# Graph network, edge stage: half of the one-hots of 32 nodes made by POOL, behind its gathers

## The chip, the cores and the metric

The kernel runs on one core of a Trainium2 chip. A core has a matmul engine (PE, or TensorE), whose weight loads the profile lists apart as PEld, a vector engine (DVE, or VectorE), a scalar engine (ACT), a general engine (POOL, or GpSimd) and a queue engine (SP) that issues transfers. POOL also issues transfers, and each of its indirect transfers (a gather of rows by index) shows in the profile as an instruction of POOL. The metric is the device time of one execution, in microseconds (us). Before the change it is 605.97 us, the median of 3 runs (604.31 to 606.23).

## The reference, cut to what matters

Four graph layers run one after the other on 1250 nodes of 512 features. The fourth one has edge attributes, and is the one that the change touches:

```python
def _L3_gnn_ref(x, edge_index, edge_attr, W1, b1, W2, b2, gamma, beta):
    src, dst = (edge_index[0], edge_index[1])
    msg = jax.nn.relu(x[src] + edge_attr)                 # 21250 edges x 512
    agg = jax.ops.segment_sum(msg, dst, num_segments=x.shape[0])
    h = x + agg
    h = jax.nn.relu(h @ W1 + b1) @ W2 + b2
    h = x + h
    ...                                                   # batch norm over the nodes
```

All is float32. The edges come sorted by `dst`, so that the edges of a short run end in a narrow range of nodes.

## The kernel before, in words

The first three layers fill the time up to about 330 us. Their neighbourhood sums are dense matmuls with a matrix of edge counts; on the way POOL makes one-hots (`hot_lo`) and low parts of split float32 numbers. The third layer's result goes to HBM as `x3_dram`, from which the fourth layer gathers.

The fourth layer's edge stage works on 42 groups (`NG`) of 512 edges, each of four tiles (`TPG`) of 128 edges, with the edges of a tile on the 128 partitions. For group g:

- SP loads 1 MB of edge attributes into `ea[g % 9]` (`RING` = 9 buffers). From the tenth group on it first waits until group g - 9 has been scattered (`scat_done`).
- POOL issues four gathers, one for each tile r: 128 rows of 512 floats of `x3_dram` go into `xg[:, g % 3, r, :]` (`XRING` = 3 buffers). From the fourth group on each gather first waits until the tile of group g - 3 in its place has been added (`add_done`). This is `gather`, and in the stage POOL does nothing else.
- DVE adds the gathered tile to the attributes, four instructions of 128x512 (`add_rows`), and then makes the one-hots of the group's four tiles in one instruction (`hot_w`, 128 x 4 x 32): column w of tile r is 1 for an edge whose destination is node w of a window of 32 nodes. It counts up `win_ready`.
- ACT applies the relu to all four tiles in place, and counts up `relu_done`.
- PE scatters: four products of `hot_w` (the weights) with `ea`, each of which sums 128 edges into 32 nodes of a PSUM bank. The function `scatter` waits for `relu_done` and `win_ready`.
- For each pair of groups ACT copies the bank to `zn`, PE transposes it, and DVE adds the four windows to `x3T` (`add_pair`).

Behind the scatters run the two dense products of the layer, cut into seven chunks of nodes, each as soon as its nodes are complete (`pre_chunk`, `out_chunk` on PE, `hidden_chunk` on ACT, `add_chunk` on DVE). After the last group come the last chunk, the batch norm, the last layer norm and the store. No scheduler is involved: each engine's instructions stand in the order of the program, and semaphores alone join the engines. A wait holds up all that stands behind it on its engine.

Of the kernel before, what the change touches and what calls it, by code (L numbers as in the profile page):

```python
# [23 lines left out]
ALU = mybir.AluOpType  # L24
# [3 lines left out]
P = 128  # L28
# [7 lines left out]
TPG = 4  # L36
# [13 lines left out]
EW = 32  # L50
RING = 9
# [6 lines left out]
ACT_LOS = (2, 1, 2, 1)  # L58
NPAIR = NG // 2
LATE = 9  # L60
GROUP_CUTS = (8, 16, 22, 28, 34, 38, NG)
GNODES, SLACK = 30, 24
NODE_CUTS = [0] + [GNODES * g - SLACK for g in GROUP_CUTS[:-1]] + [N]
NCUT = len(NODE_CUTS) - 1
# [7 lines left out]
EPS = 1e-5  # L72
assert CS * (NCH - 1) + CH == N and NCODE <= 512 and NG == 2 + NT * HOTS and NG % 2 == 0 and NB * EW * 2 == P and not any(g % 2 for g in GROUP_CUTS)
assert BLOCK_SPAN * GE + 1 <= 4096 and BE < LAST < GE and (TPG * 2 + 3) * NG <= 512


def rows(j):
    return P if j < NT - 1 else TAIL


def gnn_kernel(nc, x, src, dst, edge_attr, w01, b01, w02, b02, w11, b11, w12, b12, w2, b2,
               w31, b31, w32, b32, gamma, beta, out, x3_dram):
    with ExitStack() as ctx:
# [8 lines left out]
        def at(name, shape, dtype, offset):  # L92
            return nc.alloc_sbuf_tensor_at(name, shape, dtype, offset=offset)

        def sb(name, shape, dtype):
            size = 2 if dtype in (BF16, F16) else 4
            n = 1
            for s in shape[1:]:
                n *= s
            return at(name, shape, dtype, place(n * size))  # L100

        def sem(name):
            return ctx.enter_context(nc.semaphore(name))
# [105 lines left out]
        relwT = sb("relwT", [P, TPG, NG], F32)  # L209
        srcT_i = sb("srcT_i", [P, TPG, NG], I32)  # L210
        idx4 = sb("idx4", [P, XRING, TPG], I32)
        iota_n = sb("iota_n", [P, N], F16)
        iota_c = sb("iota_c", [P, NCODE], F16)

        hot_w = at("hot_w", [P, RING, TPG, EW], F32, w11_at)
# [63 lines left out]
        xg_loaded = [[sem(f"xg_loaded{i}_{r}") for r in range(TPG)] for i in range(XRING)]  # L279
        idx_seen = sem("idx_seen")  # L280
        add_done, relu_done, win_ready = sem("add_done"), sem("relu_done"), sem("win_ready")
        scat_done, zn_ready, turn_done, win_added = sem("scat_done"), sem("zn_ready"), sem("turn_done"), sem("win_added")
        fix_x, fix_e, fix_msg, fix_done, fix_added = (sem("fix_x"), sem("fix_e"), sem("fix_msg"), sem("fix_done"), sem("fix_added"))
        fix_idx, win_cleared = sem("fix_idx"), sem("win_cleared")
# [27 lines left out]
        def at_chunk(q):  # L312

            return GROUP_CUTS[q] + (1 if NCUT - 3 <= q < NCUT - 1 else 3)

# [12 lines left out]
        def tile_rows(g, r):  # L328

            return LAST_P if g == NG - 1 and r >= 2 else P  # L330
# [4 lines left out]
        def chunk_ready(q):  # L335

            return 2 * GROUP_CUTS[q]

# [65 lines left out]
        def _(pool):  # L404
# [78 lines left out]
            def gather(g):  # L483
                slot = g % XRING
                for r in range(TPG):
                    if g >= XRING:
                        pool.wait_ge(add_done, TPG * (g - XRING) + r + 1)
                    n = max(tile_rows(g, r), 2)
                    pool.indirect_dma_start(out=xg[0:n, slot, r, :], out_offset=None, in_=x3_dram[:, :],  # L489
                                            in_offset=bass.IndirectOffsetOnAxis(ap=srcT_i[0:n, r, g:g + 1], axis=0)).then_inc(xg_loaded[slot][r], 16)  # L490

            for g in range(NG):
                gather(g)
# [3 lines left out]
        def _(act):  # L497
# [170 lines left out]

            for g in range(NG + LATE):
                if g < NG:  # L670
# [32 lines left out]
        def _(dve):  # L703
# [163 lines left out]
            with dve.If(irregular > 0):  # L867
# [4 lines left out]
                with dve.Fori(0, TPG * NG) as t:  # L872
                    dve.tensor_scalar(fixc_dst[:, :], iota_n[:, :], ends[:, bass.ds(t, 1)], None, ALU.is_equal)
                    for h in range(NT):
# [3 lines left out]
                        for q, (n0, n1) in enumerate(CUTS):  # L878
                            ins = dve.tensor_tensor(counts_x[0:rows(h), h, n0:n1], ps[0:rows(h), 4 + q, 0:n1 - n0],
                                                    counts_x[0:rows(h), h, n0:n1], ALU.add)  # L880
# [95 lines left out]
            with dve.If(irregular > 0):  # L976
                with dve.Fori(0, NG) as g:
                    for rr in range(TPG):
# [13 lines left out]
                        for cc in range(KC):  # L992
                            dve.wait_ge(fix_done, n * KC + cc + 1)
                            for q, (n0, n1) in enumerate(CUTS):
                                ins = dve.tensor_tensor(x3T[:, cc, n0:n1], ps[:, q, 0:n1 - n0], x3T[:, cc, n0:n1], ALU.add)
# [9 lines left out]
            def add_rows(g):  # L1005

                s, slot = g % RING, g % XRING
                dve.wait_ge(ea_loaded[s], 16 * (g // RING + 1) + 16 * (g == NG - 1))
                for r in range(TPG):
                    dve.wait_ge(xg_loaded[slot][r], 16 * (g // XRING + 1))  # L1010
                    n = tile_rows(g, r)
                    dve.tensor_tensor(ea[s][0:n, r, :], ea[s][0:n, r, :], xg[0:n, slot, r, :], ALU.add).then_inc(add_done, 1)  # L1012
                if g >= RING:
                    dve.wait_ge(scat_done, g - RING + 1)
                dve.tensor_tensor(hot_w[:, s, :, :], iota_n[:, 0:EW].unsqueeze(1).to_broadcast([P, TPG, EW]),
                                  relwT[:, :, g:g + 1].to_broadcast([P, TPG, EW]), ALU.is_equal).then_inc(win_ready, 1)

            def add_pair(m):

# [21 lines left out]

            for g in range(NG + LATE):
                if g < NG:
                    add_rows(g)
                for m in range(NPAIR):
                    if g == pair_at(m):
                        add_pair(m)
                for q in range(NCUT - 1):
                    if g in (at_chunk(q) + 5, at_chunk(q) + 7):
                        for cc in halves((g - at_chunk(q) - 5) // 2):  # L1050
                            add_chunk(q, cc)
# [57 lines left out]
        def _(pe):  # L1109
# [18 lines left out]
            for r in range(TPG):  # L1128
                at_k = (TPG + r) * NG
                ins = pe.transpose(ps[:, 5, at_k:at_k + NG], row["src"][:, r // 2 * BE + r % 2:(r // 2 + 1) * BE:2], ident[0:NG, 0:NG])  # L1130
# [25 lines left out]
            for j in range(NT):  # L1156
# [5 lines left out]
                for k in range(KC):  # L1162
                    g = HOTS * j + k + 2
                    count_group(g)
                    if g == FLAG_AT + 2:
# [3 lines left out]
                    ins = pe.matmul(ps[0:rows(j), 2 + j % 2, :], xT0[:, k, P * j:P * j + rows(j)], w01_s[:, k, :],  # L1169
                                    start=(k == 0), stop=(k == KC - 1))  # L1170
# [132 lines left out]
            with pe.If(irregular > 0):  # L1303
                pe.wait_ge(xT_evac, 3 * NT)
                pe.sem_inc(fix_added, 1)
                with pe.Fori(0, NG) as g:
                    for r in range(TPG):
                        n = g * TPG + r
                        pe.wait_ge(fix_msg, n * 2 + 2)
                        for cc in range(KC):  # L1310
                            pe.wait_ge(fix_added, n * KC + cc + 1)
                            for q, (n0, n1) in enumerate(CUTS):
                                ins = pe.matmul(ps[:, q, 0:n1 - n0], xg[:, 0, 0, P * cc:P * cc + P], fix_hot[:, n0:n1],
                                                start=True, stop=True)
# [6 lines left out]
            def scatter(g):  # L1321

                pe.wait_ge(relu_done, g + 1)
                pe.wait_ge(win_ready, g + 1)
                if g % 2 == 0 and g >= 4:
                    pe.wait_ge(zn_ready, g // 2 - 1)
                for r in range(2):
                    for b in range(NB):
                        at_w = EW * (g % 2 * NB + b)
                        ins = pe.matmul(ps[at_w:at_w + EW, 4 + g // 2 % 2, :], hot_w[:, g % RING, 2 * b + r, :], ea[g % RING][:, 2 * b + r, :],  # L1330
                                        start=(r == 0), stop=(r == 1))
                ins.then_inc(scat_done, 1)
# [32 lines left out]

            for g in range(NG + LATE):
                if g < NG:
                    scatter(g)
                if g % 2 == 0 and 2 <= g <= NG:
                    turn(g // 2 - 1)  # L1370
                for q in range(NCUT):
                    if g in (at_chunk(q), at_chunk(q) + 1):
                        for f in halves(g - at_chunk(q)):
                            pre_chunk(q, f)
                    if g in (at_chunk(q) + 3, at_chunk(q) + 5):
                        for cc in halves((g - at_chunk(q) - 3) // 2):
                            out_chunk(q, cc)

            for j in range(NT):
# [7 lines left out]
                if j in PE_SUMS:  # L1387
                    for cc in range(KC):
                        cols_c = slice(P * cc, P * cc + P)
                        pe.matmul(y[:, cols_c], ident[0:rows(j), 0:rows(j)], xn[0:rows(j), j, cols_c], start=True, stop=False)  # L1390
                        ins = pe.matmul(y[:, cols_c], hT[:, cc, P * j:P * j + rows(j)], ident[:, :], start=False, stop=True)
                else:
                    for cc in range(KC):
                        ins = pe.transpose(y[:, P * cc:P * cc + P], hT[:, cc, P * j:P * j + rows(j)], ident[:, :])
# [30 lines left out]
```

## Time and profile before

| | |
|---|---|
| median of 3 runs | 605.97 us (604.31 to 606.23) |
| the profiled execution, its own time | 603.49 us |
| its span | 601.8 us |
| POOL's gathers, first start to last end | 329.77 to 552.70 us |
| busy in the span: PE, DVE, POOL, ACT | 500.4, 396.4, 302.8, 252.0 us |

The profile is one execution. A page lists busy times, the span in 40 slices, and the chain of work that ended last. Idle time is put down to whoever ended it; "issue" is time in which the engine waited for nothing that the profile shows. PEclk is the clock granted to PE as a share of full speed.

### The profile page before, as it was taken

Reading aid. Unit: us, or ns where it says so; the run is one execution under the profiler, and the core shown is the slowest. Engines: PE = TensorE matmul, PEld = TensorE weight load, DVE = VectorE, ACT = ScalarE, POOL = GpSimd, SP = SyncE. Lnnn points to the kernel's source line nnn. Section 1 sums busy time; section 2 is a strip of 40 time slices with the busy share of each in tenths; the row PEclk is TensorE's granted clock in tenths of the full one; section 3 lists DMA queues with packets and bytes.
Section 4 is the critical chain, followed back from the end, with each engine's and each line's share of the span. In section 5 each row is a group of like instructions: output and inputs, shape, how many; then the busy total and the mean of one; then the engine's idle time right before and its main releaser. Section 6 shows DMA issues by size and latency. Waiting matters only on the chain.

```text
span 601.8 us, 7939 instructions
## 1 busy us (share of the span) xinstructions
PE 500.4 (83%) x2461; PEld 345.9 (57%) x2461; DVE 396.4 (66%) x894; ACT 252.0 (42%) x435; POOL 302.8 (50%) x328
## 2 busy tenths in 40 slices
PE   4999999999989998799996147477879788789875
PEld 2544459997878973599985011123525344455775
DVE  7999986768727959311375446655786677688466
ACT  7677741131465216511114334434355254536235
POOL 8998829210003104870000777777777777775000
PEclk9999999999989999799999576878989889999988
DMA  7900000000000300000493999999999999974004
GB/s 258 266 1 0 2 2 1 0 1 1 1 0 1 142 0 0 2 0 0 154 353 127 361 338 392 396 399 397 355 399 396 398 383 399 387 201 137 2 1 171
DMA packets 35604, 102.64 MB, mean 171 GB/s; under 512 B 6635, under 2 KB 7277, under 8 KB 35562
## 3 DMA queue, kind: packets, MB, share of 16 engines
q1 hardware_dynamic: 22150, 58.51, 26.1%
q0 software_dynamic: 13344, 43.53, 20.0%
q8 instruction: 20, 0.33, 0.2%
q14 instruction: 22, 0.18, 0.1%
q10 hardware_dynamic: 68, 0.09, 0.0%
HBM read 96.99 MB, written 5.12 MB: 170 GB/s over the span
## 4 chain that ended last, share of the span: by engine, by line
PE 42%; POOL 23%; DVE 11%; issue 9%; DMA 7%; ACT 5%; DVEq 2%; ACTq 0%; POOLq 0%
PE ps L1192 19%; POOL xg L489 19%; PE ps L1215 10%; DMA xg<-x_dram,srcT_i 7%; POOL hot_lo L425 4%; DVE hot_code L807 3%; PE ps L1238 2%; ACT countsT L583 2%; PE ps L1330 2%; PE ps L1351 2%; PE ps L1362 2%; PE ps L1147 1%; DVE stats L896 1%; PE ps L1169 1%; PE ps L1116 1%
## 5 line engine op out<-in xcount | busy, mean ns | idle before, releaser
L489 POOL DMA_INDIRECT xg<-x_dram,srcT_i x168 | 172.0, 1024 | 114.2 <-DMA x_dram<-xn 63.3
L1330 PE MATMUL ps<-ea,hot_w 128*32 128x512 f32 x336 | 98.0, 724 | 65.2 <-ACT ea L649 65.1
L1012 DVE TENSOR_TENSOR ea<-ea,xg 128x512 f32<-128x512 f32 x168 | 108.6, 690 | 35.1 <-DMA xg<-x_dram,srcT_i 35.1
L649 ACT ACTIVATE ea<-ea 128x2048 f32<-128x2048 f32 x41 | 78.3, 1910 | 116.0 <-DVE ea L1012 115.8
L1330 PEld LDWEIGHTS ps<-ea,hot_w 128*32 128x32 f32 x336 | 18.0, 122 | 123.2 <-ACT ea L649 70.3
L425 POOL TENSOR_SCALAR hot_lo<-iota_n,src_loT 128x128 bf16<-128x128 f16 x105 | 65.8, 643 | 5.1 <-PE ps L1147 4.2
L1027 DVE TENSOR_TENSOR x3T<-x3T,ps 128x128 f32 x84 | 24.3, 289 | 43.7 <-issue 26.4
L807 DVE TENSOR_SCALAR hot_code<-iota_c,codeT 128x380 bf16<-128x380 f16 x168 | 49.4, 353 | 2.2 <-issue 0.8
L1192 PE MATMUL ps<-counts,xs_hi 128*128 x120 | 44.8, 373 | 4.4 <-POOL xs_lo L449 4.3
L1192 PE MATMUL ps<-counts,xs_lo 128*128 x120 | 43.7, 365 | 0.0
L1169 PE MATMUL ps<-w_s,xT 128*128 128x512 f32 (+1 forms) x80 | 41.3, 598 | 0.0
L1147 PE MATMUL ps<-hot_code,hot_lo 128*128 128x380 bf16 x168 | 35.9, 337 | 5.1 <-DVE hot_code L807 2.6
L1351 PEld LDWEIGHTS ps<-x3T,w_s 128*128 128x128 f32 x224 | 33.9, 191 | 7.9 <-issue 5.9
L1351 PE MATMUL ps<-x3T,w_s 128*128 128x180 f32 (+4 forms) x224 | 37.4, 320 | 1.1 <-ACT h L667 1.1
L1362 PE MATMUL ps<-h,w_s 128*128 128x180 f32 (+4 forms) x224 | 36.8, 318 | 0.8 <-ACT h L667 0.5
L444 POOL TENSOR_TENSOR g_lo<-g_f,g_hi 128x256 fp32r<-128x256 f32 (+1 forms) x10 | 7.5, 753 | 55.5 <-ACT g_f L597 55.5
L963 DVE TENSOR_TENSOR z_lo<-ps,z_hi 128x418 f32 x12 | 7.1, 594 | 43.0 <-ACT z_hi L633 43.0
L1147 PEld LDWEIGHTS ps<-hot_code,hot_lo 128*128 128x128 bf16 x168 | 15.6, 100 | 34.4 <-DVE hot_code L807 19.0
L1362 PEld LDWEIGHTS ps<-h,w_s 128*128 128x128 f32 x224 | 34.0, 192 | 1.6 <-ACT h L667 0.7
L573 ACT ACTIVATE std<-mv,eps_s 128x1 f32<-128x1 f32 x30 | 8.8, 294 | 59.9 <-DVE mv L898 59.9
L449 POOL TENSOR_TENSOR xs_lo<-xs_f,xs_hi 128x512 fp32r<-128x512 f32 (+1 forms) x10 | 12.7, 1269 | 37.4 <-ACT xs_hi L622 37.4
L1192 PEld LDWEIGHTS ps<-counts,xs_hi 128*128 128x128 f32 x120 | 23.6, 197 | 7.2 <-issue 6.8
(180 smaller groups left out, 950.0 us busy)
## 6 DMA issues: line engine op xcount, KB each, us to landing
ea<-in_edge_attr_dram SPq DMA_DIRECT2D x41, 1024.0 KB, 10.1
w_s<-in_L_gnn_W_dram SPq DMA_DIRECT2D x5, 1024.0 KB, 8.2
xg<-x_dram,srcT_i POOLq DMA_INDIRECT x168, 7.4
xn<-in_x_dram SPq DMA_DIRECT2D x3, 768.0 KB, 8.6
x_dram<-xn SPq DMA_DIRECT2D x9, 256.0 KB
out_dram<-xn SPq DMA_DIRECT2D x9, 256.0 KB
w_s<-in_L_gnn_W_dram SPq DMA_DIRECT2D x2, 512.0 KB, 12.7
b_b<-in_L_gnn_b_dram SPq DMA_DIRECT2D x3, 256.0 KB, 10.2
```

What stands on the lines that cost most here:

```text
L425: ins = pool.tensor_scalar(hot_lo[:, slot, r, :], iota_n[:, 0:P], src_loT[:, r, g:g + 1], None, ALU.is_equal)
L489: pool.indirect_dma_start(out=xg[0:n, slot, r, :], out_offset=None, in_=x3_dram[:, :], in_offset=bass.IndirectOffsetOnAxis(ap=srcT_i[0:n, ...
L649: act.activation(ea[s][:, :, :], ea[s][:, :, :], ACT.Relu).then_inc(relu_done, 1)
L807: ins = dve.tensor_scalar(hot_code[:, slot, r, :], iota_c[:, :], codeT[:, r, g:g + 1], None, ALU.is_equal)
L1012: dve.tensor_tensor(ea[s][0:n, r, :], ea[s][0:n, r, :], xg[0:n, slot, r, :], ALU.add).then_inc(add_done, 1)
L1147: ins = pe.matmul(ps[:, 4 + slot, 0:NCODE], hot_lo[:, slot, r, :], hot_code[:, slot, r, :], start=(r == 0), stop=(r == TPG - 1))
L1169: ins = pe.matmul(ps[0:rows(j), 2 + j % 2, :], xT0[:, k, P * j:P * j + rows(j)], w01_s[:, k, :], start=(k == 0), stop=(k == KC - 1))
L1192: ins = pe.matmul(ps[:, cc, 0:CH], part[0:rows(j), j, P * cc:P * cc + P], rhs[0:rows(j), j, n], start=(first and m == 0), stop=(last and m ...
L1215: ins = pe.matmul(ps[0:rows(j), 4 + n % 2, :], act_t[:, k, P * j:P * j + rows(j)], w[:, k, :], start=(m == 0), stop=(m == len(pairs) - 1))
L1330: ins = pe.matmul(ps[at_w:at_w + EW, 4 + g // 2 % 2, :], hot_w[:, g % RING, 2 * b + r, :], ea[g % RING][:, 2 * b + r, :], start=(r == 0), ...
L1351: ins = pe.matmul(ps[:, 2 + f % 2, 0:n1 - n0], w31_s[:, k, P * f:P * f + P], x3T[:, k, n0:n1], start=(k == 0), stop=(k == KC - 1))
L1362: ins = pe.matmul(ps[:, cc % 2, 0:n], w32_s[:, k, P * cc:P * cc + P], h1[:, k, 0:n], start=(k == 0), stop=(k == KC - 1))
```

## The change

For tiles 2 and 3 of each group, POOL makes the one-hot itself, with one `tensor_scalar` of 128x32 (is node index w equal to the edge's window position?) directly behind the gather of that tile. DVE's instruction shrinks from four tiles to two. A new semaphore `hot_pool` is counted up once a group, behind POOL's second one-hot, and `scatter` waits for it as well. Since `hot_w` is a ring of 9 buffers, POOL waits for `scat_done` of group g - 9 before the first of its two one-hots, from the tenth group on.

```diff
+HOT_P = 2
...
+        hot_pool = sem("hot_pool")
...
                     pool.indirect_dma_start(out=xg[0:n, slot, r, :], out_offset=None, in_=x3_dram[:, :],
                                             in_offset=bass.IndirectOffsetOnAxis(ap=srcT_i[0:n, r, g:g + 1], axis=0)).then_inc(xg_loaded[slot][r], 16)
+                    if r >= HOT_P:
+                        if g >= RING and r == HOT_P:
+                            pool.wait_ge(scat_done, g - RING + 1)
+                        ins = pool.tensor_scalar(hot_w[:, g % RING, r, :], iota_n[:, 0:EW], relwT[:, r, g:g + 1], None, ALU.is_equal)
+                ins.then_inc(hot_pool, 1)
...
-                dve.tensor_tensor(hot_w[:, s, :, :], iota_n[:, 0:EW].unsqueeze(1).to_broadcast([P, TPG, EW]),
-                                  relwT[:, :, g:g + 1].to_broadcast([P, TPG, EW]), ALU.is_equal).then_inc(win_ready, 1)
+                dve.tensor_tensor(hot_w[:, s, 0:HOT_P, :], iota_n[:, 0:EW].unsqueeze(1).to_broadcast([P, HOT_P, EW]),
+                                  relwT[:, 0:HOT_P, g:g + 1].to_broadcast([P, HOT_P, EW]), ALU.is_equal).then_inc(win_ready, 1)
...
                 pe.wait_ge(relu_done, g + 1)
                 pe.wait_ge(win_ready, g + 1)
+                pe.wait_ge(hot_pool, g + 1)
```

The instructions of POOL in the edge stage before the change, with the semaphores that they wait for; `DMA xg<-x_dram,srcT_i` is a gather of one tile:

```order
L489 DMA xg<-x_dram,srcT_i 128x512 [waits agg_done2,x3_stored]
L489 DMA xg<-x_dram,srcT_i 128x512 x11
L489 DMA xg<-x_dram,srcT_i 128x512 [waits add_done] x154
L489 DMA xg<-x_dram,srcT_i 2x512 [waits add_done] x2
L83 UNCONDITIONAL_BRANCH
```

The same engine after the change, around the ninth and tenth groups, where the wait for `scat_done` begins:

```order
L491 DMA xg<-x_dram,srcT_i 128x512 [waits add_done] x3
L496 TENSOR_SCALAR hot_w<-iota_n,relwT 128x32
L491 DMA xg<-x_dram,srcT_i 128x512 [waits add_done]
L496 TENSOR_SCALAR hot_w<-iota_n,relwT 128x32
L491 DMA xg<-x_dram,srcT_i 128x512 [waits add_done] x3
L496 TENSOR_SCALAR hot_w<-iota_n,relwT 128x32 [waits scat_done]
L491 DMA xg<-x_dram,srcT_i 128x512 [waits add_done]
L496 TENSOR_SCALAR hot_w<-iota_n,relwT 128x32
```

An unbroken run of 168 gathers has become a run with 84 one-hots in it, one behind the third gather of a group and one behind the fourth, and each stands ahead of the next gather.

On PE the scatters of the first two groups (`hot_w` is the weight, `ea_103` and `ea_104` are two of the nine attribute buffers), before:

```order
L1330 MATMUL ps<-ea_103,hot_w 32x512 [waits relu_done,win_ready,w3_loaded,xT_evac]
L1330 MATMUL ps<-ea_103,hot_w 32x512 x3
L1330 MATMUL ps<-ea_104,hot_w 32x512 [waits win_ready,relu_done]
L1330 MATMUL ps<-ea_104,hot_w 32x512 x3
L1330 MATMUL ps<-ea_105,hot_w 32x512 [waits win_ready,relu_done]
```

and after:

```order
L1338 MATMUL ps<-ea_103,hot_w 32x512 [waits win_ready,relu_done,hot_pool,w3_loaded,xT_evac]
L1338 MATMUL ps<-ea_103,hot_w 32x512 x3
L1338 MATMUL ps<-ea_104,hot_w 32x512 [waits hot_pool,win_ready,relu_done]
L1338 MATMUL ps<-ea_104,hot_w 32x512 x3
L1338 MATMUL ps<-ea_105,hot_w 32x512 [waits hot_pool,win_ready,relu_done]
```

Nothing has moved there; each group's first product has one wait more. On DVE the order is the same too, and one instruction of each group is 128x64 where it was 128x128.

## Rows read from the trace of the kernel before

**Rows 1.** The page: the chain that ended last, shares of the span by line.
```profile
PE ps L1192 19%; POOL xg L489 19%; PE ps L1215 10%; DMA xg<-x_dram,srcT_i 7%; POOL hot_lo L425 4%; DVE hot_code L807 3%; PE ps L1238 2%; ACT countsT L583 2%; PE ps L1330 2%; PE ps L1351 2%; PE ps L1362 2%; PE ps L1147 1%; DVE stats L896 1%; PE ps L1169 1%; PE ps L1116 1%
```

**Rows 2.** The chain in order of time, end of edge stage: start us, us, what.
```profile
513.59 9.28 DMA xg<-x_dram,srcT_i
...
531.58 1.91 PE ps L1330 x8
...
560.90 0.94 ACT ea L651
...
570.19 3.68 PE ps L1351 x32
```

**Rows 3.** POOL's timeline, first and last gathers: start us, us, instruction, idle before.
```profile
329.77 1.20 POOL L489 DMA_INDIRECT xg<-x_dram,srcT_i  x1 [63.28 <-DMA x_dram<-xn]
...
551.55 1.15 POOL L489 DMA_INDIRECT xg<-x_dram,srcT_i  x1 [0.30 <-DVE ea L1012]
```

**Rows 4.** The gathers' line by itself: durations, idle before, landing.
```profile
L489 POOL DMA_INDIRECT xg<-x_dram,srcT_i x168: 880/946/1458, 329.8 to 551.5; - x168
...
  issue: 46.6, 153
  DVE ea L1012: 4.3, 14
...
DMA to landing us min/median/max: 2.5/7.4/9.7
```

**Rows 5.** Stretches 329.77:552.70, 365:525 and 530:552.70: busy us (instructions) by engine, clock, DMA share, GB/s.
```profile
329.77:552.70 222.93, 158.26 (x698) 76.10 (x700) 144.90 (x313) 96.51 (x80) 172.05 (x168) 0.84 0.97 362
365.00:525.00 160.00, 121.74 (x524) 57.95 (x524) 108.00 (x234) 71.04 (x62) 123.13 (x122) 0.87 1.02 392
530.00:552.70 22.70, 20.62 (x114) 12.64 (x114) 18.39 (x44) 11.21 (x11) 17.71 (x17) 1.00 0.67 192
```

**Rows 6.** Waits in 329.77:552.70: us in total, times, longest.
```profile
PE ps L1330 <- ACT ea L649: 65.1, 26, 15.7
DVE ea L1012 <- DMA xg<-x_dram,srcT_i: 35.1, 43, 3.1
```

**Rows 7.** POOL's timeline, two runs of small compute instructions.
```profile
29.85 9.24 POOL L425 TENSOR_SCALAR hot_lo<-iota_n,src_loT 128x128 bf16<-128x128 f16 x15
95.74 13.96 POOL L437 TENSOR_TENSOR xn<-xn,b_b 128x512 f32<-128x512 f32 x10
253.96 12.53 POOL L455 TENSOR_TENSOR xn<-xn,b_b 128x512 f32<-128x512 f32 x10
```

**Rows 8.** Groups of POOL by shape: x count, busy us, mean ns, idle before.
```profile
L449 POOL TENSOR_TENSOR xs_lo<-xs_f,xs_hi 128x512 fp32r<-128x512 f32 x9 | 11.4, 1268 | 37.1 <-ACT xs_hi L622 37.1
L444 POOL TENSOR_TENSOR g_lo<-g_f,g_hi 128x256 fp32r<-128x256 f32 x9 | 6.8, 755 | 55.0 <-ACT g_f L597 55.0
L405 POOL MEMSET ident<- 128x128 f32 x1 | 0.2, 204 | 0.3 <-POOLq L1411 0.3
```

**Rows 9.** DVE and POOL timelines: one line of DVE, and POOL beside it.
```profile
132.53 0.59 DVE L850 TENSOR_TENSOR h_lo<-h_f,h_hi 128x418 fp32r<-128x418 f32 x1
133.41 2.42 POOL L440 TENSOR_TENSOR w_lo<-w_s,w_hi 128x1024 fp32r<-128x1024 f32 x1 [23.71 <-ACT w_hi L568]
133.72 2.56 DVE L850 TENSOR_TENSOR h_lo<-h_f,h_hi 128x418 fp32r<-128x418 f32 x1
```

**Rows 10.** DVE's adds and one-hots: durations ns min/median/max, first and last start.
```profile
L1012 DVE TENSOR_TENSOR ea<-ea,xg x168: 671/686/765, 337.1 to 556.5; 128x512 f32<-128x512 f32 x166, 1x512 f32<-1x512 f32 x2
L1015 DVE TENSOR_TENSOR hot_w<-iota_n,relwT x42: 273/284/331, 342.2 to 557.1; 128x128 f32<-128x128 f16 x42
```

**Rows 11.** The timeline around the last group, and PE's first scatter.
```profile
344.45 5.36 PE L1330 MATMUL ps<-ea,hot_w 128*32 128x512 f32 x16 [15.68 <-ACT ea L649]
...
557.07 0.27 DVE L1015 TENSOR_TENSOR hot_w<-iota_n,relwT 128x128 f32<-128x128 f16 x1
560.79 1.06 ACT L651 ACTIVATE ea<-ea 128x1024 f32<-128x1024 f32 x1
```

## The prediction, on record before the changed kernel ran

> **What bounds the kernel now.** I read the chain of waits first. Over the whole span the gathers' line on POOL has 19% of it, as much as the costliest dense product, and the landing of gathers 7% more [rows 1]. In order of time the reader sees the chain run through gather after gather on POOL up to the one issued at 513.59 us, pass over its landing to DVE and ACT, and stay mostly on PE from the scatter at 531.58 us on [rows 2].
>
> Next, POOL's own times. The first gather starts at 329.77 us, the last one ends at 551.55 + 1.15 = 552.70 us [rows 3]: 222.9 us for 168 gathers, 1.327 us each, 5.31 us a group. Their mean is 172.05 / 168 = 1.024 us [rows 5], and nearly all the rest is a gap of 0.30 us before each: 153 gaps are put to "issue" and only 14, with 4.3 us in all, to DVE's adds [rows 4]. A gap of 4.3 / 14 = 0.31 us is no longer than one put to "issue", so POOL is never held by the ring of three `xg` buffers. It simply runs through its list.
>
> Could the transfers be what paces it? Between 365 and 525 us the DMA share is 1.02 at 392 GB/s, which looks full. But after 530 us, when the attribute loads are done, the share is 0.67, and a gather takes 17.71 / 17 = 1.042 us, no less than the 1.024 of all [rows 5]. Relieved transfers don't make POOL faster. The loads fill what is left, and wait for scatters themselves. Downstream there is room: DVE is busy for 144.9 of 222.9 us and ACT for 96.5 [rows 5]; DVE waits 35.1 us for gathers, PE 65.1 us for the relu [rows 6]. PE is the next engine (158.3 of 222.9 us), and from 530 us on it is 91% busy [rows 5]. So POOL's list sets the rate of the stage, and PE has a backlog near its end.
>
> **What is taken from DVE.** 42 one-hots of 128x128 take 0.284 us each [rows 10]; of half the width each saves at most 0.14 us, 6 us in all. DVE waits for the gathers behind them, so this shortens a wait and not the path. The last one, at 557.07 us, ends at 557.34, and the relu of the last group starts only at 560.79 [rows 11]: it too is covered. I count 0. If DVE were the bound it would be worth 6 us.
>
> **What is put on POOL.** 84 one-hots of 128x32, each between two gathers except the last. No instruction of that shape is in the trace. From above: the same operation at 128x128 runs back to back at 9.24 / 15 = 0.616 us [rows 7], and a quarter of the width can't cost more. From below: a two-input POOL instruction takes 1.268 us at 512 columns and 0.755 us at 256 [rows 8], so 0.0020 us a column and 0.24 us fixed, 0.31 us at 32 columns; a plain memset of 128 columns takes 0.204 us [rows 8]. I take the row of the same operation and subtract 96 columns at that slope: 0.616 - 0.192 = 0.42 us. The gap of 0.30 us before a gather I leave as it is. It may go either way: if it is preparation that POOL's queue can do beside a running instruction, a one-hot hides up to 0.30 of its 0.42 us in it and costs 0.12; if such a gap also comes before each one-hot, it costs 0.72. The nearest rows, compute behind compute, show neither, so the middle stands.
>
> **A port shared with DVE.** At 132.53 us DVE's two-input instruction from SBUF takes 0.59 us alone; the same one at 133.72 us, started 0.31 us after POOL's L440, takes 2.56 us and ends after POOL's 2.42 [rows 9]. POOL loses as well: ten additions take 13.96 us at 95.74 us, where such DVE instructions run beside them, and 12.53 us at 253.96 us [rows 7], 0.14 us each. In the edge stage DVE's adds and one-hots, all of two inputs, fill 168 x 0.686 + 42 x 0.284 = 127 us [rows 10] of 222.9, 57% of the time. A one-hot that comes upon one waits for half of 0.69 us on average: 0.57 x 0.34 = 0.20 us; none if POOL always gets in first. I take 0.08 us, between 0 and the 0.14 of the additions.
> The Trainium skill ("SBUF — State Buffer", section "Who interferes with whom") says that a DVE instruction with two SBUF inputs contends with a GpSimd instruction that reads SBUF, and that the later of the two is fully blocked until the other is done. That speaks against this change; the trace agrees for DVE, with 2.56 for 0.59 us. By that rule in full the port term is 0.20 us and the sum 10 us more than mine; without it, 7 us less.
>
> **The waits that are new.** POOL's wait for `scat_done` of group g - 9 begins with the tenth group, at about 329.8 + 9 x 5.31 = 377.6 us. The first two scatters run from 344.45 to 349.81 us [rows 11], some 28 us earlier, so it is met already. Were it not, each later gather would queue behind it. PE's wait for `hot_pool` comes from a one-hot issued right behind the group's last gather. That gather still has to land (2.5 us at least, 7.4 in the median [rows 4]) and pass DVE and ACT, so the one-hot of half a microsecond is there first. Both cost 0. SP's loads wait for scatters and simply come later.
>
> **What the end gives back.** The last group's adds and one-hot are done at 557.34 us and its relu starts at 560.79, because ACT waited in order for an earlier product of PE. With a slower POOL, PE has no backlog, and these 3.5 us are no longer lost.
>
> **Sum.** 84 x (0.42 + 0.08) = 42.0 us, less 3.5: +38.5 us. On the profiled execution's 603.5 us that makes 642.0. That execution is 2.5 us below the median of the runs shown, 605.97, so in terms of the median I forecast 644.5, say **645 us**. POOL's stretch would be 265 us instead of 223, a group 6.3 us.
>
> **The rivals.**
> - *The switch is dear.* A gap of 0.30 us before each one-hot too, with the port in full: 0.42 + 0.30 + 0.20 = 0.92 us, 84 x 0.92 - 3.5 = +74, **680 us**. For it: every gather has such a gap, whatever it waits for [rows 4]. Against it: compute instructions in a row show none [rows 7].
> - *The one-hot hides in the gap.* 0.12 us each and no port wait: 84 x 0.12 - 3.5 = +6.6, **613 us**. For it: the gap is so constant that it may be preparation. Against it: then it should hide behind the gather before it already.
> - *Not slower: the gathers get shorter.* The mean gather is 1.024 us, the median 0.946 [rows 4, 5]; the excess, 168 x 0.078 = 13.1 us, could be the full transfer rings pushing back at POOL. A pause between gathers would then let the rings drain. With one-hots at 0.12 us: 10.1 - 3.5 - 13.1 = -6.5, **599.5 us**, faster than before. It wins only below (3.5 + 13.1) / 84 = 0.20 us for a one-hot. Against it: between 530 and 552.70 us, with the share at 0.67, gathers are not shorter.
> - *PE's clock.* PE would be busy for 60% of the stretch instead of 71%. The granted clock is 0.87 in the middle of the stage and 1.00 at its end [rows 5]. Should the end now run at half clock, the dense products behind the last gather would take double. A run of 32 of them takes 3.68 us at full clock [rows 2], and the last chunk has two such runs, the chunk before it two halves: about 10 us now, 10 us more then: **655 us**.
> - *DVE was the bound.* Then 6 us are won, 600 us; its waits speak against it, and I give it no share of its own.
>
> **How the numbers follow.** Forecast 0.68, dear switch 0.12, hidden in the gap 0.13, clock 0.04, shorter gathers 0.03. The forecast's own range takes the one-hot with its port wait at 0.31 to 0.70 us: +22.5 to +55.3, so 629 to 661. The range that holds 8 in 10 reaches to both sides of it, into the clock and part of the two larger rivals: **620 to 672 us**. What a measurement of this kernel can tell from no change is about 0.3%, 1.8 us. Faster by more than that: 0.02. Within it: 0.02. Slower: 0.96.
>
> **What would show it.** The first gather still starts near 330 us, and POOL's stretch is longer by 84 times the spacing that a one-hot adds: gather to one-hot to gather in POOL's timeline gives this spacing directly (1.75 us by my sum, against 1.25 for a plain median gather with its gap). POOL stays without long waits; neither `scat_done` nor `hot_pool` ends one. The gathers' landing falls below 7.4 us, since the transfers are less crowded, and the DMA share in the stage falls below 1. DVE's waits for gathers grow from 35 us to some 75. From the last gather's end to the end of the span it is 45.5 us instead of 49.1. The prediction is wrong if POOL's stretch grows by much less than 25 us, or if the stretch behind the last gather changes by more than a few microseconds.

## The result, and the profile after

| | before | after |
|---|---|---|
| median of 10 runs each | 603.91 us (601.98 to 607.69) | 645.23 us (642.89 to 648.84) |
| ratio, with its 95% interval | | 1.0678 [1.0646, 1.0709] |
| the profiled execution, its span | 603.49, 601.8 us | 642.23, 640.5 us |
| POOL's stretch, first gather's start to last gather's end | 329.77 to 552.70: 222.9 us | 327.36 to 593.21: 265.9 us |
| behind it, to the end of the span | 49.1 us | 47.3 us |

The kernel is 41.3 us slower. In the two profiled executions the span grows by 38.7 us: POOL's stretch by 42.9, less 2.4 because the first gather happened to start earlier, less 1.8 behind the last gather.

The page after the change, its chain by line; it answers to the row of before [rows 1]:

```profile
POOL xg L491 19%; PE ps L1199 18%; PE ps L1222 9%; DMA xg<-x_dram,srcT_i 9%; DVE hot_code L814 5%; POOL hot_w L496 5%; DVE ea L1019 2%; ACT countsT L590 2%; PE ps L1245 2%; DVE counts L825 2%; DVEq L818 1%; DVE stats L903 1%; DVE xn L923 1%; PE ps L1123 1%; PE ps L1370 1%
```

POOL's one-hots (L496) are new in it with 5%. POOL's two groups in the edge stage of the changed kernel (count, busy us, mean ns, then the idle time before them and who ended it):

```profile
L491 POOL DMA_INDIRECT xg<-x_dram,srcT_i x168 | 177.5, 1056 | 103.0 <-DMA x_dram<-xn 63.4 <-issue 35.0 <-DVE ea L1019 4.6
L496 POOL TENSOR_SCALAR hot_w<-iota_n,relwT 128x32 f32<-128x32 f16 x84 | 47.0, 560 | 2.9
```

With the gathers' 172.05 us and their gaps of 46.6 + 4.3 us before [rows 4, 5], the 42.9 us come apart as follows (the rounded parts, and records that overlap a little, add up to 43.1):

| part of POOL's stretch | change |
|---|---|
| 83 one-hots ahead of a gather (47.0 us less the last one's 1.0) | +46.0 us |
| gaps before them | +2.9 us |
| the gathers, 177.5 for 172.0 us | +5.5 us |
| gaps before the gathers, 39.6 for 50.9 us | -11.3 us |

POOL's timeline of the changed kernel, its first gathers, and later a pair around a long one-hot (start us, us, instruction, idle before):

```profile
330.12 0.95 POOL L491 DMA_INDIRECT xg<-x_dram,srcT_i  x1 [0.30 <-issue]
331.10 0.39 POOL L496 TENSOR_SCALAR hot_w<-iota_n,relwT 128x32 f32<-128x32 f16 x1
331.66 1.02 POOL L491 DMA_INDIRECT xg<-x_dram,srcT_i  x1 [0.17 <-issue]
...
395.29 1.14 POOL L496 TENSOR_SCALAR hot_w<-iota_n,relwT 128x32 f32<-128x32 f16 x1
396.59 1.19 POOL L491 DMA_INDIRECT xg<-x_dram,srcT_i  x1 [0.17 <-issue]
```

and DVE's timeline beside the second piece:

```profile
394.37 2.51 DVE L1019 TENSOR_TENSOR ea<-ea,xg 128x512 f32<-128x512 f32 x4
396.81 0.21 DVE L1022 TENSOR_TENSOR hot_w<-iota_n,relwT 128x64 f32<-128x64 f16 x1
```

Undisturbed, a one-hot takes 0.39 us, and gather to gather with one between is 331.66 - 330.12 = 1.54 us instead of 1.25. The gap before the gather has shrunk to 0.17 us. Inside DVE's run of four adds the same one-hot takes 1.14 us, and the next gather 1.19.

Two lines by themselves (durations ns min/median/max, first and last start), and the gathers' landing:

```profile
L496 POOL TENSOR_SCALAR hot_w<-iota_n,relwT x84: 380/391/1409, 331.1 to 593.2; 128x32 f32<-128x32 f16 x84
DMA to landing us min/median/max: 2.5/5.9/8.1
```

The stretch from POOL's first gather to the end of its last, and its middle (busy us of PE, PEld, DVE, ACT, POOL; clock, DMA share, GB/s); they answer to the first two of [rows 5]:

```profile
327.36:593.21 265.85, 172.42 (x720) 81.91 (x722) 146.75 (x320) 98.78 (x82) 223.48 (x251) 0.80 0.88 304
365.00:565.00 200.00, 138.62 (x568) 66.29 (x569) 113.59 (x251) 73.06 (x64) 168.27 (x188) 0.80 0.91 319
```

The waits in the stage, which answer to [rows 6], are:

```profile
PE ps L1338 <- ACT ea L656: 93.9, 31, 15.9
DVE ea L1019 <- DMA xg<-x_dram,srcT_i: 71.9, 56, 4.5
```

The transfers are less crowded (0.91 for 1.02, landing in 5.9 for 7.4 us), and everyone downstream waits longer. Neither view puts a wait of PE to POOL's one-hots, or one of POOL to PE's scatters.

### The profile page after: what moved, and what is told of

Its sections match the earlier page's. It is cut to its first block, busy times and chain, and to the rows that moved or that the text cites. A ratio compares the mean times of both kernels' runs of the same rounds, so it can differ in the third digit from the quotient of the medians.

```text
span 640.5 us, 8042 instructions
## 1 busy us (share of the span) xinstructions
PE 510.1 (80%) x2461; PEld 348.2 (54%) x2461; DVE 394.8 (62%) x894; ACT 252.1 (39%) x435; POOL 355.5 (56%) x412
## 4 chain that ended last, share of the span: by engine, by line
PE 35%; POOL 24%; DVE 15%; DMA 9%; issue 9%; ACT 5%; DVEq 2%; POOLq 0%; SPq 0%; ACTq 0%
POOL xg L491 19%; PE ps L1199 18%; PE ps L1222 9%; DMA xg<-x_dram,srcT_i 9%; DVE hot_code L814 5%; POOL hot_w L496 5%; DVE ea L1019 2%; ACT countsT L590 2%; PE ps L1245 2%; DVE counts L825 2%; DVEq L818 1%; DVE stats L903 1%; DVE xn L923 1%; PE ps L1123 1%; PE ps L1370 1%
## 5 line engine op out<-in xcount | busy, mean ns | idle before, releaser
L491 POOL DMA_INDIRECT xg<-x_dram,srcT_i x168 | 177.5, 1056 | 103.0 <-DMA x_dram<-xn 63.4
L1338 PE MATMUL ps<-ea,hot_w 128*32 128x512 f32 x336 | 106.4, 779 | 94.0 <-ACT ea L656 93.9
L1019 DVE TENSOR_TENSOR ea<-ea,xg 128x512 f32<-128x512 f32 x168 | 110.5, 695 | 72.2 <-DMA xg<-x_dram,srcT_i 71.9
L496 POOL TENSOR_SCALAR hot_w<-iota_n,relwT 128x32 f32<-128x32 f16 x84 | 47.0, 560 | 2.9
L1370 PE MATMUL ps<-h,w_s 128*128 128x180 f32 (+4 forms) x224 | 38.3, 327 | 0.8 <-ACT h L674 0.5
L1370 PEld LDWEIGHTS ps<-h,w_s 128*128 128x128 f32 x224 | 35.8, 200 | 1.6 <-ACT h L674 0.7
L970 DVE TENSOR_TENSOR z_lo<-ps,z_hi 128x418 f32 x12 | 7.1, 594 | 43.1 <-ACT z_hi L640 43.1
```

Of the source, the lines that this page charges most:

```text
L496: ins = pool.tensor_scalar(hot_w[:, g % RING, r, :], iota_n[:, 0:EW], relwT[:, r, g:g + 1], None, ALU.is_equal)
L1370: ins = pe.matmul(ps[:, cc % 2, 0:n], w32_s[:, k, P * cc:P * cc + P], h1[:, k, 0:n], start=(k == 0), stop=(k == KC - 1))
```

## The experiments

POOL's list explained the size, but the profile left four things open: whether what DVE saves counts at all; whether the cost goes by the number of one-hots; why 30 of the 84 one-hots (and some gathers) are far above their median; and whether POOL's list was the only limit before the change. In each profile the stretch is again from the first gather's start to the last one's end.

**DVE's half alone.** POOL makes none.

```diff
-                    if r >= HOT_P:
-                        ...
-                        ins = pool.tensor_scalar(hot_w[:, g % RING, r, :], ...)
-                ins.then_inc(hot_pool, 1)
...
-                pe.wait_ge(hot_pool, g + 1)
...
-                        ins = pe.matmul(..., hot_w[:, g % RING, 2 * b + r, :], ...)
+                        ins = pe.matmul(..., hot_w[:, g % RING, r, :], ...)
```

> DVE makes two one-hots, POOL none, and PE uses tiles 0 and 1's one-hots for tiles 2 and 3 as well (so the sums of tiles 2 and 3 go to wrong nodes). Theory: 0 against the kernel before, within 2 us, POOL's stretch 221 to 225 us. Rival (DVE counts): 3 to 6 us faster.

Measured: 603.53 us against 603.40, ratio 1.0003 [0.9976, 1.0031], stretch 224.1 us. What DVE saves is worth nothing that shows, and the rival's 3 to 6 us are out.

**POOL's half alone.** DVE makes all four, and POOL's go to a buffer of their own.

```diff
-                        ins = pool.tensor_scalar(hot_w[:, g % RING, r, :], iota_n[:, 0:EW], ...)
+                        ins = pool.tensor_scalar(hot_x[:, g % RING, r - HOT_P, :], iota_n[:, 0:EW], ...)
...
-                dve.tensor_tensor(hot_w[:, s, 0:HOT_P, :], ...).then_inc(win_ready, 1)
+                dve.tensor_tensor(hot_w[:, s, :, :], ...).then_inc(win_ready, 1)
```

> DVE makes all four one-hots again, POOL still makes two, into a buffer that nobody reads; PE still waits for POOL's. Theory (POOL's list sets the stage's rate): what DVE makes is off the path, so the time is that of the changed kernel, +39 to +43 us against the kernel before, POOL's stretch 264 to 268 us. Rival (DVE's time counts too, the halved one-hot gave back part of the loss): 42 times 0.07 us more, +44 or above.

Measured: 649.18 us against 603.40 (4 runs, 644.09 to 650.51), ratio 1.0769 [1.0730, 1.0808], stretch 269.3 us. That is +45.8 us, above the theory's band and in the rival's. Since the run before excludes the rival's mechanism, I gave the excess to the port that DVE and POOL share, and ran it again beside the changed kernel.

> The changed kernel once more, beside the next run. Theory and rival alike: +40 to +43 us against the kernel before.

> The run in which DVE makes all four one-hots and POOL two for nobody, once more, beside the changed kernel. Theory (DVE's own time is off the path, but its two-input one-hot of 128x128 holds the port 0.07 us longer than that of 128x64): more than the changed kernel by 1 to 5 us, POOL's stretch by 2 to 4 us, with more of POOL's one-hots above 0.42 us than in the changed kernel. Rival (the first difference was scatter between runs): within 1 us of the changed kernel.

Measured on one chip: the changed kernel 645.91 us (6 runs), this one 646.42 (7 runs), against 603.67: ratios 1.0681 [1.0649, 1.0714] and 1.0702 [1.0675, 1.0728]. The stretches are 268.0 and 267.8 us, the one-hots' sums 49.6 and 48.3 us. They differ by 0.5 us. My explanation by the port falls: the first excess did not come back. Its cause stays open. The same kernel gave 1.0769 once and 1.0702 the next time, with intervals that don't meet, and the two profiles of the changed kernel differ by 2.1 us in the stretch; so a difference of a few us between runs on different chips says nothing here. What does stand is that 84 instructions added to POOL make the whole loss, whoever uses what they write.

**One one-hot a group.** Tile 3 only: `HOT_P = 3` instead of 2.

> POOL makes one one-hot a group (tile 3), DVE three. Theory: each one-hot adds its own spacing to POOL's list, 42.9 / 84 = 0.51 us, so 42 of them add 21 us: +20 to +23. Rival (the cost is one of the change of work on POOL once a group, or the stage had a slack that the first one-hot uses up): +35 or more in the first case, under +15 in the second.

Measured: 625.24 us against 603.40, ratio 1.0345 [1.0301, 1.0388], +21.8 us, stretch 248.2 us. The theory holds, the rivals are out. With full adds the first one-hot a group costs about as much as the second (21.8 of 41.3 us).

**Both behind the fourth gather.**

```diff
-                    if r >= HOT_P:
-                        if g >= RING and r == HOT_P:
-                            pool.wait_ge(scat_done, g - RING + 1)
-                        ins = pool.tensor_scalar(hot_w[:, g % RING, r, :], ...)
+                if g >= RING:
+                    pool.wait_ge(scat_done, g - RING + 1)
+                for r in range(HOT_P, TPG):
+                    ins = pool.tensor_scalar(hot_w[:, g % RING, r, :], ...)
```

> POOL makes both one-hots of a group behind the fourth gather, one right behind the other. Theory of gaps (a gather behind a one-hot has 0.17 us of gap instead of 0.30 and takes 0.08 us longer, once a group now instead of twice): net 42 x 0.05 = 2 us more than the changed kernel, +41 to +45 against the kernel before. Rival (what a one-hot costs above its 0.39 us is waiting for DVE's port, and a pair of them waits once): up to 7 us less than the changed kernel, +34 to +38.

Measured: 643.20 us against 603.40, ratio 1.0674 [1.0611, 1.0738], +39.8 us, stretch 264.6 us. The one-hots' mean is 0.550 us, 46.2 us in sum. The time is between the two bands, and no further from the changed kernel than runs scatter. A pair doesn't halve the waiting: of the 14 us above 0.39 us each, 1 is gone and not 7. The gaps' part can't be told from it.

**The port.** The changed kernel with DVE's adds shortened, so that DVE hardly holds two inputs from SBUF:

```diff
-                    dve.tensor_tensor(ea[s][0:n, r, :], ea[s][0:n, r, :], xg[0:n, slot, r, :], ALU.add).then_inc(add_done, 1)
+                    dve.tensor_tensor(ea[s][0:n, r, 0:8], ea[s][0:n, r, 0:8], xg[0:n, slot, r, 0:8], ALU.add).then_inc(add_done, 1)
```

> The changed kernel with DVE's adds cut from 512 to 8 columns (so the other 504 columns of a message are the attributes alone); the number of instructions and all waits stay. Theory (30% of POOL's one-hots wait for DVE's two-input adds to leave a shared port): nearly all 84 one-hots now take 0.39 us, their sum falls from 47.0 to 33 to 35 us, and POOL's stretch by at least 12 us, from 265.9 to 254 or less. Rival (the long one-hots come from POOL itself, its transfers or their rings): 15 to 38 of them stay above 0.42 us, sum about 47 us, stretch 262 to 268 us.

Measured: 618.76 us against 604.88, ratio 1.0239 [1.0190, 1.0288], stretch 241.4 us. The changed kernel with short adds, POOL's groups, and then its one-hots by themselves:

```profile
L491 POOL DMA_INDIRECT xg<-x_dram,srcT_i x168 | 166.7, 992 | 102.8 <-DMA x_dram<-xn 63.2 <-issue 32.8 <-DVE ea L1019 6.8
L496 POOL TENSOR_SCALAR hot_w<-iota_n,relwT 128x32 f32<-128x32 f16 x84 | 32.6, 389 | 2.9
```

```profile
L496 POOL TENSOR_SCALAR hot_w<-iota_n,relwT x84: 380/386/504, 333.3 to 571.1; 128x32 f32<-128x32 f16 x84
```

The longest one-hot is 0.50 us instead of 1.41, and their sum falls from 47.0 to 32.6 us: 14.4 us were waits caused by DVE's adds. The gathers fall too, from 177.5 to 166.7 us, which I had not expected, and 24.4 us go from the stretch. The rival is out. The run shows that long adds of DVE hold POOL's instructions up; that they do it at a port is the prediction's account of it.

**The kernel before with the same short adds.** The same edit, no one-hots on POOL.

> The kernel before with the same short adds (the other 504 columns of a message are the attributes alone). If the long ones among the gathers (mean 1.024, median 0.95 us) come from DVE's adds as well, their sum falls from 172 to about 160 us and POOL's stretch from 222.9 to about 211. If they come from POOL's transfers, sum and stretch stay within 3 us, and the difference to the short-add run of the changed kernel is then 84 x (0.39 + 0.03 + 0.08 - 0.13) = 31 us.

Measured: 603.54 us against 604.88, ratio 0.9972 [0.9941, 1.0004]: no difference that can be told. Its gathers as a group, POOL's waits for the adds, the landing of the gathers, and the middle of the stage with its end (columns as above), in four views:

```profile
L489 POOL DMA_INDIRECT xg<-x_dram,srcT_i x168 | 159.6, 950 | 120.8 <-DMA x_dram<-xn 63.6 <-issue 40.2 <-DVE ea L1012 17.0
```

```profile
POOL xg L489 <- DVE ea L1012: 17.0, 36, 2.2
```

```profile
DMA to landing us min/median/max: 3.5/9.5/13.7
```

```profile
365.00:525.00 160.00, 118.82 (x522) 59.54 (x524) 47.29 (x234) 69.11 (x61) 116.24 (x123) 0.90 1.02 393
530.00:552.00 22.00, 20.98 (x115) 12.50 (x114) 8.48 (x44) 11.06 (x11) 11.19 (x12) 1.00 0.48 140
```

The long gathers of the kernel before came from DVE's adds as well: their sum falls by 12.4 us, and behind the first one (1.20 us in both) none is above 1.1 us now, where 33 were. The stretch gets shorter by less than expected (216.9 us, where I had 211, for 222.9), and the time doesn't follow at all. POOL now waits for the ring of `xg`: idle time of 17.0 us in 36 places, up to 2.2 us, is put to DVE's adds, where before 14 had 0.3 us each, and with 57.2 us for 50.9 us all the gaps together take back half of what the gathers gave. A gather lands in 9.5 us instead of 7.4 with the DMA share still at 1.02, and PE is 95% busy behind 530 us. From the last gather's end to the end of the span it is 57.4 us instead of 49.1. The chain that ended last shows the same hand-over. In this run it leaves POOL with the gather issued at 507.39 us, passes over its landing, an add and a relu, and is mostly on PE from 522.64 us on:

```profile
507.39 13.06 DMA xg<-x_dram,srcT_i
520.67 1.92 ACT ea L649
522.64 3.63 PE ps L1330 x8
```

In the kernel before it leaves POOL at 513.59 us [rows 2], 39 us before the last gather ends, so the gathers behind that don't decide there. In the changed kernel it goes through them up to 586.04 us, 7 us before the end of the last one.

The difference between the two short-add runs, 24.6 us in the stretch and 15.2 in the time, is less than the 31 us of the list, because the one without one-hots is held up elsewhere. Whether transfers or PE come first there is not shown: no run relieves one of them alone.

**A write in place of the one-hot.**

```diff
-                        ins = pool.tensor_scalar(hot_w[:, g % RING, r, :], iota_n[:, 0:EW], relwT[:, r, g:g + 1], None, ALU.is_equal)
+                        ins = pool.memset(hot_w[:, g % RING, r, :], 0.0)
```

> The changed kernel, but POOL writes zeros (memset of 128x32) where it made one-hots, so it reads nothing from SBUF there (and tiles 2 and 3 add nothing to the nodes). Theory: only instructions that read on POOL wait for DVE's port, so no memset is long; a memset takes some 0.1 to 0.2 us, the gather behind it has its short gap, and the time is +5 to +15 us against the kernel before. Rival (the port holds writes back too, or the cost is one of changing POOL's kind of work): about a third of the memsets reach 0.5 to 1.4 us, +20 us or more.

Measured: 603.73 us against 604.88, ratio 1.0001 [0.9973, 1.0029], stretch 222.1 us. POOL's gathers as a group, the memsets' line by itself, and POOL's timeline around two of them:

```profile
L491 POOL DMA_INDIRECT xg<-x_dram,srcT_i x168 | 170.1, 1013 | 103.6 <-DMA x_dram<-xn 63.2 <-issue 35.3 <-DVE ea L1019 5.1
```

```profile
L496 POOL MEMSET hot_w<- x84: 138/143/153, 332.9 to 551.3; 128x32 f32 x84
```

```profile
354.13 0.15 POOL L496 MEMSET hot_w<- 128x32 f32 x1
354.45 0.95 POOL L491 DMA_INDIRECT xg<-x_dram,srcT_i  x1 [0.17 <-issue]
355.39 0.15 POOL L496 MEMSET hot_w<- 128x32 f32 x1
355.70 0.95 POOL L491 DMA_INDIRECT xg<-x_dram,srcT_i  x1 [0.17 <-issue]
```

84 instructions more on POOL, and no loss that can be told; I had expected 5 to 15. Not one memset is above 0.153 us, in the same places among the same adds: what waits for DVE is reading. And from gather to gather it is 355.70 - 354.45 = 1.25 us, as without a memset: its 0.15 us lie wholly in what the gap of 0.30 us loses.

**Where POOL's list begins to decide.** One one-hot a group, with the short adds.

> One one-hot a group on POOL, and the short adds (504 of 512 columns of a message are the attributes alone), so that DVE hardly holds the port. POOL's list is then 168 x 1.254 + 42 x 0.37 = 226 us, about what it is in the kernel before. Theory (the stage has a second limit, transfers and PE, at about the pace of the kernel before, and POOL's list decides only above it): +0 to +4 us against the kernel before. Rival (each one-hot costs its part from the first on): half of the +14 us that two a group cost with short adds, +6 to +9.

Measured: 604.34 us against 603.67, ratio 1.0023 [0.9998, 1.0048], stretch 226.0 us:

```profile
L491 POOL DMA_INDIRECT xg<-x_dram,srcT_i x168 | 163.2, 971 | 108.8 <-DMA x_dram<-xn 63.5 <-issue 34.0 <-DVE ea L1019 11.2
L496 POOL TENSOR_SCALAR hot_w<-iota_n,relwT 128x32 f32<-128x32 f16 x42 | 16.6, 395 | 1.4
```

The first one-hot a group costs nothing that can be told against the kernel before, and some 2 to 3 us against the run with short adds alone (+0.7 for -1.3 us, 1.0023 for 0.9972), though the stretch is 9 us longer than there. The second costs 13 us. The rival's 6 to 9 us are out. Stretch against time, all in us (the time as the difference of medians from the kernel before on the same chip):

| kernel | POOL's stretch | time |
|---|---|---|
| before, short adds | 216.9 | -1.3 |
| memsets on POOL | 222.1 | -1.2 |
| before | 222.9 | 0 |
| DVE's half alone | 224.1 | +0.1 |
| one one-hot, short adds | 226.0 | +0.7 |
| two one-hots, short adds | 241.4 | +13.9 |
| one one-hot | 248.2 | +21.8 |
| both behind the fourth gather | 264.6 | +39.8 |
| changed kernel | 265.9 | +41.3 |
| POOL's half alone, again | 267.8 | +42.8 |
| changed kernel, again | 268.0 | +42.2 |
| POOL's half alone | 269.3 | +45.8 |

Up to about 226 us the time doesn't move by more than the runs scatter; beyond it, the time follows the stretch: +13.9 us where the stretch is 18.5 us longer than before, +41.3 where it is 42.9 longer. Where between 226 and 241 us the list takes over is not measured.

## Why the prediction was right, point by point, and where its steps were off

- **POOL's list sets the rate.** Right for the changed kernel. For the kernel before it was one limit of two: with a stretch 6 us shorter the time is the same, POOL waits for its ring, and the chain ends in a long run of PE. I had read the constant gaps as "POOL is never held, so it alone decides", and the row behind 530 us only as showing that relieved transfers don't help POOL; neither says what a shorter list would bring. The sum survived because a longer list is all that this change makes, and because the kernel before lies close to where the list decides: with one-hots on POOL the added time is only 0.5 to 4.6 us less than the added stretch.
- **What is taken from DVE: 0.** Right within 0.3%, by the run with DVE's half alone.
- **The one-hot at 0.42 us.** It takes 0.39 us alone. The slope of the two-input rows [rows 8] served well for a single-input instruction.
- **The gap of 0.30 us left as it is.** Wrong by 0.13 us. Behind a one-hot the gap is 0.17 us; against that stand 0.03 us before the one-hot and 0.08 us more in the gather behind it (a median of 1.03 for 0.95, with short adds too and not behind a memset; why stays open). The truth fell near the middle between the rival "hides in the gap" and the dear switch, but part of the gap does hide work: the memset shows 0.13 us of it, a one-hot keeps a net of 0.02.
- **The port at 0.08 us.** This is the mis-sized term. The one-hots' mean is 0.560 us against 0.39 undisturbed: 0.17 us each and 14 us in sum, where I had 7. The estimate of 0.57 x 0.34 = 0.20 us at full weight was nearer than my 0.08, but in part by luck, for both its factors were off: 30 of the 84 one-hots waited (0.36 of them), for 0.48 us on average. The longest took 1.02 us above 0.39, so one can wait for longer than the one add of 0.69 us that I allowed it. The Trainium skill ("SBUF — State Buffer", "Who interferes with whom") says that a DVE instruction with two SBUF inputs contends with a GpSimd instruction that reads SBUF, not with one that only writes it. The runs agree with both halves: one-hots beside full adds take 0.560 us in the mean and beside short ones 0.389, and no memset beside full adds takes more than 0.153.
- **The sum.** 0.50 us a one-hot forecast, 42.9 / 84 = 0.51 measured. Against the 42.0 us of the sum the port was 7.5 us too low and the one-hot itself 2.5 us too high; the gaps and the gathers, which I had left unchanged, came to 2.9 + 5.5 - 11.3 = -2.9 us; and the last one-hot, 1.0 us, has no gather behind it. The close total is owed in part to errors that cancel, and so is the time: I forecast +38.5 us and measured +41.3, and 645 met 645.23 because I started from a median of 605.97 us, which came out at 603.91 over more runs.
- **What the end gives back.** 3.5 us forecast, 1.8 in the profile of the changed kernel and 1.6 to 3.5 in the other five profiles with one-hots on POOL and full adds. The last group's relu still starts 2.7 us after its one-hot (at 599.44, for 596.76), again behind a product of PE, where it was 3.5 us before, so "no longer lost" was wrong:

```profile
596.56 0.20 DVE L1022 TENSOR_TENSOR hot_w<-iota_n,relwT 128x64 f32<-128x64 f16 x1
598.94 0.61 ACT L674 ACTIVATE h<-ps,cols 128x120 f32<-128x120 f32 x2 [6.26 <-PE ps L1370]
599.44 1.06 ACT L658 ACTIVATE ea<-ea 128x1024 f32<-128x1024 f32 x1
```

- **The new waits: 0.** Right; neither shows in the lists of waits.
- **The rival "the gathers get shorter".** Its source was wrong: of the 13 us above the median gather 12.4 are waits caused by DVE's adds, since they go with the short adds while the transfers stay full. A pause can't drain them, and the one-hots lengthened the gathers instead.
- **PE's clock.** In the stage the granted clock fell from 0.84 to 0.80, behind the last gather from 0.93 to 0.90. The rival's doubling did not come: the last chunk's run of 32 products takes 3.68 us again, as in [rows 2], and the time behind the last gather shrank.

```profile
608.85 3.68 PE ps L1359 x32
```

## What to carry to other kernels

An instruction moved to an engine that runs without a break costs what it adds to the spacing there (0.51 us a one-hot, nothing for a memset), however idle that engine looks by its share (POOL: 50% of the span), and what the donor saves counts only if the chain runs through it. Ask next what the moved instruction shares with the busy neighbour: here 14.4 of the 42.9 us were POOL's one-hots waiting for DVE's adds. And an engine that never waits need not be the only limit: a second one at nearly the same pace can stay hidden until the list gets shorter (look where the chain leaves the engine for good), so price a gain and a loss on the same engine apart.

## What the runs showed of the hardware that I had not expected

- An indirect gather issued by POOL is lengthened by DVE's two-input adds: 1.024 us in the mean and, behind the first, 33 of 167 above 1.1 us with full adds; 0.950 us and none above 1.1 with adds of 8 columns, at the same DMA share of 1.02.
- A POOL instruction that reads doesn't always slip in between DVE's back-to-back adds at once: a one-hot of 0.39 us took up to 1.41, which is 1.02 us more, and an add takes 0.69.
- Of the 0.30 us between two gathers 0.13 can hold other work: a memset of 0.144 us between them leaves their spacing at 1.25 us.
- A POOL `tensor_scalar` of 128x32 takes 0.39 us, a memset of the same shape 0.144 us.
